# Scans, transposes and the residual add moved in a chunked gated linear attention kernel with FFN

## The chip, the cores and the metric

The kernel runs on the 8 cores of one Trainium2 chip. Every core works on its own 2048 of the 16384 tokens and exchanges nothing with the others. The time is the device time of the slowest core, in microseconds (us).

## The reference, cut to what matters

```python
x = x + attn(layernorm(x))          # 16 heads of 64, D = 1024, one sequence of 16384
x = x + ffn(layernorm(x))           # silu(x Wg) * (x Wu), then Wd; hidden 3072, int weights / 127

# attn:
q, k, v = heads(x Wq), heads(x Wk), heads(x Wv)
a = sigmoid(heads(x Wg))
h_t = a_t[:, None] * h_(t-1) + k_t[:, None] * v_t[None, :]      # 64 x 64 state of a head
y_t = q_t . h_t
return layernorm(y) Wo
```

The gates are smaller than one, so that a core starts its recurrence 256 tokens ahead of its own and needs no state from the core before it.

## The kernel before, in words

Two parts run one after the other on each core, with a barrier between them. The first is the attention, the second (from the barrier near line 758) the second layernorm and the FFN. The change touches only the first.

The attention goes over the tokens in groups: one warm-up group of 2 tiles of 128 tokens, then four groups of 4 tiles. A tile is two chunks of 64 tokens, and it is called a window (w) in the loop. Group by group three things are done.

- **Front units** (`prep_front`, lines 290 to 346): `emit_loads` loads x; `u_tile` (305) is the layernorm of one tile on ACT (11 activations, lines 256 to 282), then a DMA transpose of the tile into `s_xlnT`, issued from SP (312); `u_gblk` (322) is one eighth of the gate projection, 8 matmuls (329), then Exp and Ln on ACT (335, 339), which leave -log(a) in `s_S`. That is 13 units.
- **finish** (348 to 471): the V projection in 8 PSUM groups with a DVE cast each (369, 376); 64 prefix sums over chunks on DVE (391), 32 for the first four chunks and 32 for the last four, each lot followed by two activations over 2048 columns (401 writes `s_E`, the decays, 405 writes `s_Er`, their inverse); then the Q and K projections (434), whose evacuations on DVE multiply with `s_E` and `s_Er` (450). They use six PSUM banks in turn, beginning at bank 0 (`rp`, 422). The warm-up group has only four chunks and no Q.
- **emit_loop** (479 to 716): a DMA transpose of `s_kt` into `s_ktm` (482), then per chunk the products Q K (577) and K V (600), the masking (590) and the state update (615, 626), per window the output (653, 663), its casts to `s_y` (679), its DMA transpose (692), its layernorm statistics on ACT (`emit_yln`, again lines 256 to 275), and the output projection of the window before it (`emit_be_late`, 519): 16 matmuls (524) into the two banks `p_pp`, then for each half two DVE operations (538, 545) through `s_nL` and an addition to `s_xr` on POOL (549), then the store to `x2d` (555). The transposed y is written over `s_E`, whose columns of pair q = 2w and 2w+1 belong to window w.

What sets the order: every engine runs its queue in the order in which the program adds to it, and waits are on semaphore counts. While the loop of one group is written down, the front units of the next group are spliced in after each window:

```python
            if par == 1 and splice:
                sched = {4: [5, 0, 4, 4], 2: [7, 6]}[npair]
                for _ in range(min(sched[w], len(splice))):
                    splice.pop(0)()
```

So with four windows, the loads and the four layernorm tiles come after window 0, nothing after window 1, four gate units after window 2 and four after window 3. With two windows (warm-up) it is seven units and six.

## Time and profile before

| | us |
|---|---|
| runs, median (lowest to highest of 2) | 1518.07 (1518.06 to 1518.08) |
| the profiled execution, its own time | 1518.69 |
| its span on the slowest core (core 6) | 1517.2 |
| spans of the 8 cores | 1507.8 to 1517.2 |
| busy on core 6: PE, DVE, ACT, POOL | 925.5, 492.8, 329.7, 178.0 |

The span runs from the first to the last instruction of a core. On core 6 the weights arrive in the first 72 us, the attention lasts from there to the store that is issued at 860 us, and the rest is the second layernorm and the FFN. Busy time is summed over the whole span. PE is nearly full in the FFN, and in the attention all engines have gaps, so the question is which of them the others wait for. Rows call matmul PE, its weight loads PEld, VectorE DVE, ScalarE ACT, GpSimd POOL, SyncE SP; L391 is line 391 of the kernel before.

### The profile page before, as it was taken

How to read it: one execution, taken by the hardware profiler on the slowest of the kernel's cores; microseconds unless marked ns; L12 is line 12 of the kernel's file. 1: busy time of each engine (PE TensorE's matmuls, PEld its weight loads, DVE VectorE, ACT ScalarE, POOL GpSimd, SP SyncE). 2: the span in 40 equal slices, each digit the busy share in tenths (PEclk: the TensorE clock that was granted, in tenths of full speed). 3: DMA queues.
4: the chain of work that ended last, by engine and by line, in shares of the span. 5: the costliest groups of instructions: out<-in, count | busy, mean ns of one | idle time of the engine just before them, and what ended most of it. 6: DMA issues, size and time to landing. Idle time of an engine off the chain costs nothing.

```text
span 1517.2 us, 17821 instructions; the slowest of 8 cores (1507.8 to 1517.2 us)
## 1 busy us (share of the span) xinstructions
PE 925.5 (61%) x5812; PEld 444.9 (29%) x5892; DVE 492.8 (32%) x896; ACT 329.7 (22%) x686; POOL 178.0 (12%) x225
## 2 busy tenths in 40 slices
PE   0025384548263784548264300049999999999997
PEld 0003231323132332323132100014444444444443
DVE  0023244444545354534546344201222222210110
ACT  0032611372208401372203122101111111100000
POOL 2000000121002110121002200001110111101100
PEclk9967596669675886669676655569999999999999
DMA  9922100432015110431011255874433443403222
GB/s 144 156 42 66 42 1 1 81 94 63 14 35 124 53 42 1 95 81 63 14 35 48 81 120 131 153 99 43 42 32 39 42 42 30 55 29 112 99 95 97
DMA packets 144297, 99.98 MB, mean 66 GB/s; under 512 B 123344, under 2 KB 123344, under 8 KB 144208
## 3 DMA queue, kind: packets, MB, share of 16 engines
q0 software_dynamic: 72816, 81.02, 26.4%
q1 hardware_dynamic: 71392, 17.83, 6.2%
q8 instruction: 49, 0.80, 0.2%
q14 instruction: 40, 0.33, 0.1%
HBM read 93.86 MB, written 16.78 MB: 73 GB/s over the span
## 4 chain that ended last, share of the span: by engine, by line
PE 50%; DVE 15%; ACT 11%; DMA 11%; issue 5%; another core or an unknown queue 5%; POOL 1%; DVEq 1%; ACTq 0%; POOLq 0%; SPq 0%
PE p_d L883 11%; PE p_g L844 11%; PE p_u L857 11%; DVE s_nL L391 6%; DMA s_x2T<-s_a 5%; PE p_fr L329 4%; DMA s_wd<-wdi 3%; PE p_pp L434 2%; PE p_pp L524 2%; ACT s_nL L256 2%; ACT s_nL L259 2%; PE p_py L434 2%; DVE s_ht L615 2%; DVE s_y L679 2%
## 5 line engine op out<-in xcount | busy, mean ns | idle before, releaser
L844 PE MATMUL p_g<-s_x2T,s_wgu 128*128 128x512 bf16 x753 | 181.6, 381 | 156.2 <-DMA s_wgu<-wui 155.4
L857 PE MATMUL p_u<-s_x2T,s_wgu 128*128 128x512 bf16 x752 | 179.9, 379 | 0.8
L883 PE MATMUL p_d<-s_wd,s_hff 128*128 128x512 bf16 x753 | 165.1, 379 | 2.0 <-DVE s_hff L863 1.2
L863 DVE SCALAR_TENSOR_TENSOR s_hff<-p_u,s_act 128x512 bf16<-128x512 f32 x96 | 66.4, 692 | 291.9 <-PE p_u L857 262.1
L844 PEld LDWEIGHTS p_g<-s_x2T,s_wgu 128*128 128x128 bf16 x768 | 75.4, 98 | 247.2 <-issue 157.5
L850 ACT ACTIVATE s_act<-p_g 128x512 f32<-128x512 f32 x96 | 57.3, 597 | 270.1 <-PE p_g L844 270.1
L329 PE MATMUL p_fr<-s_xlnT,s_wg 128*128 128x512 bf16 (+1 forms) x318 | 74.2, 392 | 54.2 <-DMA s_xlnT<-s_xln 41.2
L391 DVE TENSOR_TENSOR_SCAN s_nL<-s_S 128x64 f32<-128x64 bf16 x288 | 89.7, 311 | 47.1 <-ACT s_Er L405 17.1
L524 PE MATMUL p_pp<-s_wo,s_E 128*128 128x512 bf16 x241 | 78.2, 493 | 41.1 <-ACT s_stats L273 32.5
L434 PE MATMUL p_pp<-s_xlnT,s_wq 128*128 128x512 bf16 x128 | 37.9, 463 | 105.8 <-DVE s_qt L450 105.8
L883 PEld LDWEIGHTS p_d<-s_wd,s_hff 128*128 128x128 bf16 x768 | 75.1, 98 | 92.0 <-issue 1.7
L857 PEld LDWEIGHTS p_u<-s_x2T,s_wgu 128*128 128x128 bf16 x768 | 75.2, 98 | 90.8 <-issue 0.3
L653 PE MATMUL p_py<-s_V,s_P 64*64 64x64 bf16 x256 | 29.2, 234 | 81.9 <-DVE s_P L590 81.9
L615 DVE TENSOR_TENSOR s_ht<-p_st,s_h 64x512 f32<-64x512 f32 x72 | 49.6, 689 | 56.6 <-PE p_st L600 49.0
L890 DVE TENSOR_TENSOR s_x<-s_x,p_d 128x1024 f32<-128x1024 f32 x16 | 19.6, 1222 | 148.1 <-PE p_d L883 148.1
L256 ACT ACTIVATE s_nL<-s_y 128x1024 f32<-128x1024 bf16 x16 | 16.9, 1057 | 228.2 <-DVE s_h L626 227.6
L401 ACT ACTIVATE s_E<-s_nL 128x2048 bf16<-128x2048 f32 x9 | 17.2, 1909 | 198.1 <-DVE s_nL L391 198.1
L329 PEld LDWEIGHTS p_fr<-s_xlnT,s_wg 128*128 128x128 bf16 x320 | 32.5, 105 | 94.2 <-issue 72.7
L506 POOL COPY s_VS<-s_V 64x1024 bf16<-64x1024 bf16 x16 | 16.6, 1040 | 370.8 <-PE p_py L663 281.6
L549 POOL TENSOR_TENSOR s_xr<-s_xr,s_nL 128x512 f32<-128x512 f32 x32 | 40.4, 1261 | 165.9 <-DVE s_nL L545 165.9
L679 DVE CAST s_y<-p_py 64x512 bf16<-64x512 f32 x64 | 44.1, 689 | 43.8 <-PE p_py L663 33.9
L538 DVE SCALAR_TENSOR_TENSOR s_nL<-p_pp,s_stats,s_bwB 128x512 f32<-128x512 f32 x32 | 24.0, 751 | 103.7 <-PE p_pp L524 70.8
(105 smaller groups left out, 1097.2 us busy)
## 6 DMA issues: line engine op xcount, KB each, us to landing
s_x<-x2d POOLq DMA_DIRECT2D x32, 512.0 KB, 4.7
s_x<-xs POOLq DMA_DIRECT2D x18, 512.0 KB, 4.5
s_xr<-xs POOLq DMA_DIRECT2D x16, 512.0 KB, 4.0
x2d<-s_xr POOLq DMA_DIRECT2D x16, 512.0 KB, 3.2
out<-s_x POOLq DMA_DIRECT2D x16, 512.0 KB, 3.0
s_wd<-wdi POOLq DMA_DIRECT2D x1, 6144.0 KB, 43.4
s_wgu<-wgi POOLq DMA_DIRECT2D x24, 256.0 KB, 4.3
s_wgu<-wui POOLq DMA_DIRECT2D x24, 256.0 KB, 5.3
```

Of the source, the lines that this page charges most:

```text
L256: O.add("s", lambda s: s.activation(s_nL[:, 1024:2048], src_ap, AF.Copy, accum_out=st(0)), wait=list(wait_src) + [(VE, init_ve)], inc=SE)
L329: O.add("t", lambda t, p=p, j=j, bank=bank: t.matmul(p_fr[bank][:, 0:ntok], s_wg[:, 1024 * j + TILE * p:1024 * j + TILE * (p + 1)], s_xlnT ...
L391: O.add("v", lambda e, cc=cc, p=p: e.tensor_tensor_scan(s_nL[:, 512 * (cc % 4) + C * p:512 * (cc % 4) + C * (p + 1)], s_S[:, 512 * p + C * ...
L434: ntok=ntok: t.matmul(bank6(bank, ntok), s_w[:, 1024 * j + TILE * p:1024 * j + TILE * (p + 1)], s_xlnT[:, 512 * j:512 * j + ntok], start=( ...
L524: O.add("t", lambda t, w=w, j=j, hf=hf: t.matmul(p_pp[hf][:], s_E[:, 512 * j + TILE * w:512 * j + TILE * (w + 1)], s_wo[:, 1024 * j + 512 ...
L615: O.add("v", lambda v, par=par, hp=hp, hs=hs: v.tensor_tensor(s_ht[64 * hp:64 * (hp + 1), :].rearrange("p (q o) -> p q o", o=C), p_st[64 * ...
L679: v.tensor_copy(s_y[64 * par2:64 * (par2 + 1), ysl:ysl + 1024].rearrange("p (q two o) -> p q two o", two=2, o=C)[:, :, hp, :], p_py[64 * h ...
L844: addD("t", lambda t, buf=buf, t4=t4, j=j, pb=pb: t.matmul(p_g[pb][:], s_wgu[buf][:, TILE * j:TILE * (j + 1)], s_x2T[:, 2048 * j + 512 * t ...
L850: addD("s", lambda s, pb=pb: s.activation(s_act2[:], p_g[pb][:], AF.Silu, scale=SCL), wait=[(TE, TE.n), (VE, hff_of.get(1 - pb, 0))], inc=SE)
L857: addD("t", lambda t, buf=buf, t4=t4, j=j, pb=pb: t.matmul(p_u[pb][:], s_wgu[buf][:, 1024 + TILE * j:1024 + TILE * (j + 1)], s_x2T[:, 2048 ...
L863: addD("v", lambda v, hc=hc, t4=t4, pb=pb: v.scalar_tensor_tensor(s_hff[:, 2048 * hc + 512 * t4:2048 * hc + 512 * (t4 + 1)], p_u[pb][:], S ...
L883: addD("t", lambda t, ts=ts, buf=buf, hf=hf, hcc=hcc: t.matmul(p_d[buf][:, 512 * hf:512 * (hf + 1)], s_hff[:, 2048 * hcc + TILE * ts:2048 ...
```

## The change

It makes six edits.

1. The four transposes of a group leave the layernorm units and become a unit of their own, `u_xt`, which waits once for the last layernorm and issues them one after the other.
2. The first 32 prefix sums of a group leave `finish` for a new last front unit, `u_scan0`, with their two activations. The one that writes `s_E` leaves out the columns of window 3, which are still in use by the old group, and `finish` writes them.
3. In `emit_be_late` the two DVE operations work in place in `p_pp` (PSUM) in place of `s_nL`, and the residual addition moves from POOL to DVE.
4. The transpose of `s_kt` becomes two, one for each half of the chunks; windows 0 and 1 wait for the first only.
5. There are 15 units now, and the table of how many are spliced in after each window is another.
6. The Q and K projections begin at bank 2.

```diff
                 G["ln1_se"][tt] = d
+            return run
+
+        def u_xt():
+            for tt in range(nt):
                 O.dma("sy", ST, lambda sy, tt=tt: sy.dma_start(
                     out=s_xlnT[:].rearrange("p (j q c) -> p j q c",
                                             j=8, q=4, c=TILE)[:, :, tt, :],
                     in_=s_xln[:, 1024 * tt:1024 * (tt + 1)].rearrange(
                         "p (j c) -> p j c", j=8),
                     transpose=True),
-                    wait=[(SE, d), (TE, G["qk_te"])])
-                xt_ep[tt] = O.close_epoch(ST)
-            return run
+                    wait=([(SE, SE.n), (TE, G["qk_te"])] if tt == 0 else ()))
+            ep = O.close_epoch(ST)
+            for tt in range(nt):
+                xt_ep[tt] = ep
...
-        units = [u_tile(tt) for tt in range(nt)] + [u_gblk(p) for p in range(8)]
-        units.insert(0, emit_loads)
+        def u_scan0():
+            sd = SE.n
+            first = True
+            for cc in range(min(4, nch)):
+                for p in range(8):
+                    O.add("v", lambda v, cc=cc, p=p: v.tensor_tensor_scan(
+                        s_nL[:, 512 * cc + C * p:512 * cc + C * (p + 1)],
+                        s_S[:, 512 * p + C * cc:512 * p + C * (cc + 1)],
+                        s_S[:, 512 * p + C * cc:512 * p + C * (cc + 1)],
+                        0.0, ALU.add, ALU.bypass),
+                        wait=([(SE, sd)] if first else ()))
+                    first = False
+            G["scan0_ve"] = VE.n
+            O.add("s", lambda s: s.activation(
+                s_E[:, 0:2048].rearrange("p (c q o) -> p c q o",
+                                         q=8, o=C)[:, :, 0:6, :],
+                s_nL[:, 0:2048].rearrange("p (c q o) -> p c q o",
+                                          q=8, o=C)[:, :, 0:6, :],
+                AF.Exp, scale=-1.0),
+                wait=[(VE, G["scan0_ve"]), (TE, G["e_wo_te2"])], inc=SE)
+            O.add("s", lambda s: s.activation(
+                s_Er[:, 0:2048], s_nL[:, 0:2048], AF.Exp, scale=1.0), inc=SE)
+            G["e0_done"] = SE.n
+
+        units = ([emit_loads] + [u_tile(tt) for tt in range(nt)] + [u_xt] +
+                 [u_gblk(p) for p in range(8)] + [u_scan0])
...
-            e_done = 0
-            for half in range(2 if nch > 4 else 1):
-                clo, chi = 4 * half, min(4 * (half + 1), nch)
+            O.add("s", lambda s, nch=nch: s.activation(
+                s_E[:, 0:512 * min(4, nch)].rearrange(
+                    "p (c q o) -> p c q o", q=8, o=C)[:, :, 6:8, :],
+                s_nL[:, 0:512 * min(4, nch)].rearrange(
+                    "p (c q o) -> p c q o", q=8, o=C)[:, :, 6:8, :],
+                AF.Exp, scale=-1.0),
+                wait=[(VE, G["scan0_ve"]), (TE, G["e_wo_te"]),
+                      (SE, G["e0_done"])], inc=SE)
+            e_done = SE.n
+            if nch > 4:
                 firstv = True
-                for cc in range(clo, chi):
+                for cc in range(4, nch):
                     for p in range(8):
                         O.add("v", lambda e, cc=cc, p=p: e.tensor_tensor_scan(
                             s_nL[:, 512 * (cc % 4) + C * p:512 * (cc % 4) + C * (p + 1)],
                             s_S[:, 512 * p + C * cc:512 * p + C * (cc + 1)],
                             s_S[:, 512 * p + C * cc:512 * p + C * (cc + 1)],
                             0.0, ALU.add, ALU.bypass),
-                            wait=([(SE, s_done if half == 0 else 0),
-                                   (SE, 0 if half == 0 else e_done)]
-                                  if firstv else ()))
+                            wait=([(SE, e_done)] if firstv else ()))
                         firstv = False
...
+                O.add("s", lambda s: s.activation(
+                    s_E[:, 2048:4096], s_nL[:, 0:2048], AF.Exp, scale=-1.0),
+                    wait=[(VE, scan_done)], inc=SE)
+                O.add("s", lambda s: s.activation(
+                    s_Er[:, 2048:4096], s_nL[:, 0:2048], AF.Exp, scale=1.0),
+                    inc=SE)
                 e_done = SE.n
...
-            rp = [0]
+            rp = [2]
...
+        half_cols = 512 * nch // 2
+        O.dma("sy", KT, lambda sy, half_cols=half_cols: sy.dma_start(
+            out=s_ktm[:, 0:half_cols].rearrange("p (m c) -> p m c", c=TILE),
+            in_=s_kt[:, 0:half_cols].rearrange("p (m c) -> p m c", c=TILE),
             transpose=True),
             wait=[(VE, FR["qk_done"]), (TE, G["st_last"])])
-        ktm_ep = O.close_epoch(KT)
+        ktm_ep0 = O.close_epoch(KT)
+        O.dma("sy", KT, lambda sy, half_cols=half_cols: sy.dma_start(
+            out=s_ktm[:, half_cols:2 * half_cols].rearrange(
+                "p (m c) -> p m c", c=TILE),
+            in_=s_kt[:, half_cols:2 * half_cols].rearrange(
+                "p (m c) -> p m c", c=TILE),
+            transpose=True))
+        ktm_ep1 = O.close_epoch(KT)
...
                 O.add("v", lambda v, hf=hf, sl=sl, r_ap=r_ap:
                       v.scalar_tensor_tensor(
-                          s_nL[:, 0:512], p_pp[hf][:], r_ap, s_bwB[:, sl],
+                          p_pp[hf][:], p_pp[hf][:], r_ap, s_bwB[:, sl],
                           ALU.mult, ALU.add),
-                      wait=([(TE, TE.n), (SE, yst[w]), (GE, GE.n)] if hf == 0
-                            else [(GE, GE.n)]),
+                      wait=([(TE, TE.n), (SE, yst[w])] if hf == 0 else ()),
                       inc=VE)
-                O.add("v", lambda v, sl=sl, nrm_ap=nrm_ap:
+                O.add("v", lambda v, hf=hf, sl=sl, nrm_ap=nrm_ap:
                       v.scalar_tensor_tensor(
-                          s_nL[:, 512:1024], s_wsB[:, sl], nrm_ap,
-                          s_nL[:, 0:512], ALU.mult, ALU.add),
+                          p_pp[hf][:], s_wsB[:, sl], nrm_ap,
+                          p_pp[hf][:], ALU.mult, ALU.add),
                       inc=VE)
-                O.add("g", lambda g_, sl=sl, xsl=xsl: g_.tensor_add(
+                O.add("v", lambda v, hf=hf, sl=sl, xsl=xsl: v.tensor_add(
                     s_xr[:, xsl + sl.start:xsl + sl.stop],
                     s_xr[:, xsl + sl.start:xsl + sl.stop],
-                    s_nL[:, 512:1024]),
-                    wait=[(GX, xr_ep[w]), (VE, VE.n)], inc=GE)
+                    p_pp[hf][:]),
+                    wait=([(GX, xr_ep[w])] if hf == 0 else ()), inc=VE)
...
-                wait=[(VE, VE.n), (GE, GE.n)])
+                wait=[(VE, VE.n)])
...
-                      wait=([(KT, ktm_ep), (VE, pstu[par])] if h == 0 else ()),
+                      wait=([(KT, ktm_ep0 if w < (nch + 3) // 4 else ktm_ep1),
+                             (VE, pstu[par])] if h == 0 else ()),
...
             if par == 1 and splice:
-                sched = {4: [5, 0, 4, 4], 2: [7, 6]}[npair]
+                sched = {4: [6, 4, 4, 9], 2: [7, 8]}[npair]
                 for _ in range(min(sched[w], len(splice))):
                     splice.pop(0)()
```

How the queues stand after it, first on PE, around the end of window 1 and the start of window 2 in the loop of the first full group. `p_pp<-s_wo,s_E` is the output projection of window 0, `p_fr<-s_xlnT,s_wg` the gate units of the next group, `p_py<-s_qt,s_kt` and `p_st<-s_V,s_ktm` the first products of window 2. Before:

```order
L663 MATMUL p_py<-s_h,s_qt 64x64
L524 MATMUL p_pp<-s_wo,s_E 128x512 x16
L577 MATMUL p_py<-s_qt,s_kt 64x64 x16
L600 MATMUL p_st<-s_V,s_ktm 64x64 x16
L577 MATMUL p_py<-s_qt,s_kt 64x64 x16
L600 MATMUL p_st<-s_V,s_ktm 64x64 x16
```

and with the change:

```order
L707 MATMUL p_py<-s_h,s_qt 64x64
L567 MATMUL p_pp<-s_wo,s_E 128x512 x16
L336 MATMUL p_fr<-s_xlnT,s_wg 128x512 x32
L620 MATMUL p_py<-s_qt,s_kt 64x64 x16
L643 MATMUL p_st<-s_V,s_ktm 64x64 x16
L620 MATMUL p_py<-s_qt,s_kt 64x64 x16
L643 MATMUL p_st<-s_V,s_ktm 64x64 x16
```

Four gate units (32 matmuls) now stand ahead of window 2; four more stand ahead of window 3 as before, and those that stood ahead of the last output projection are gone from there.

On DVE, from the last output cast of that loop (window 3) to the first evacuation of Q. Before:

```order
L679 CAST s_y<-p_py 64x8x64 x4
L615 TENSOR_TENSOR s_ht<-p_st,s_h 64x512 x2
L626 TENSOR_TENSOR s_h<-s_ht,s_ec 128x512
L538 SCALAR_TENSOR_TENSOR s_nL<-p_pp,s_stats,s_bwB 128x512
...
L376 CAST s_V<-p_py 128x512 x2
L376 CAST s_V<-p_fr 128x512 x2
L391 SCALAR_TENSOR_TENSOR s_nL<-s_S 128x64 x64
L409 CAST s_ec<-s_E 128x64
L450 TENSOR_TENSOR s_qt<-p_pp,s_E 128x512 x2
```

and with the change:

```order
L659 TENSOR_TENSOR s_ht<-p_st,s_h 64x512 x2
L670 TENSOR_TENSOR s_h<-s_ht,s_ec 128x512
L582 SCALAR_TENSOR_TENSOR p_pp<-p_pp,s_stats,s_bwB 128x512
...
L592 TENSOR_TENSOR s_xr<-s_xr,p_pp 128x512
L357 SCALAR_TENSOR_TENSOR s_nL<-s_S 128x64 x32
L582 SCALAR_TENSOR_TENSOR p_pp<-p_pp,s_stats,s_bwB 128x512
...
L407 CAST s_V<-p_fr 128x512 x2
L429 SCALAR_TENSOR_TENSOR s_nL<-s_S 128x64 x32
L444 CAST s_ec<-s_E 128x64
```

The first 32 prefix sums (L357) now stand between the residual work of window 2 and that of window 3, ahead of all eight V casts; the other 32 (L429) stay behind the casts.

On SP, the transposes of the same loop. Before:

```order
L482 DMA_TRANSPOSE s_ktm<-s_kt 128x32x128
L692 DMA_TRANSPOSE s_E<-s_y 128x8x128
L312 DMA_TRANSPOSE s_xlnT<-s_xln 128x8x128 x4
L692 DMA_TRANSPOSE s_E<-s_y 128x8x128 x3
L482 DMA_TRANSPOSE s_ktm<-s_kt 128x32x128
```

and with the change:

```order
L518 DMA_TRANSPOSE s_ktm<-s_kt 128x16x128
L524 DMA_TRANSPOSE s_ktm<-s_kt 128x16x128
L736 DMA_TRANSPOSE s_E<-s_y 128x8x128
L318 DMA_TRANSPOSE s_xlnT<-s_xln 128x8x128 x4
L736 DMA_TRANSPOSE s_E<-s_y 128x8x128 x3
```

The order is the same but for the split of `s_ktm`; what differs is that the first of the four x transposes now waits for the last of the four layernorms, where each waited for its own before.

## Rows read from the trace of the kernel before

**Rows 1.** Chain of waits, core 6, 275 to 443 us: start us, us, what.
```profile
275.83 0.92 PE p_st L600 x14
...
318.02 1.25 ACT s_xln L282
...
324.16 5.65 PE p_pp L524 x15
329.81 7.06 PE p_fr L329 x32
...
348.89 1.16 ACT s_nL L256 x2
...
360.87 0.43 PE p_pp L524 x2
...
371.14 0.70 DVE s_V L376
...
437.26 5.50 DMA s_ktm<-s_kt
```
**Rows 2.** DVE in order of time, 380 to 412 us, with idle time ahead and its releaser.
```profile
380.08 13.94 DVE L391 TENSOR_TENSOR_SCAN s_nL<-s_S 128x64 f32<-128x64 bf16 x32
398.31 1.87 DVE L391 TENSOR_TENSOR_SCAN s_nL<-s_S 128x64 f32<-128x64 bf16 x5 [4.28 <-ACT s_Er L405]
400.65 10.56 DVE L391 TENSOR_TENSOR_SCAN s_nL<-s_S 128x64 f32<-128x64 bf16 x27 [0.47 <-DVE s_nL L391]
```
**Rows 3.** SP transposes of x and of kt, by line; x2T from the DMA list.
```profile
L312 SPq DMA_TRANSPOSE s_xlnT<-s_xln x18: 1232/1233/1307, 103.7 to 661.0; - x18
DMA to landing us min/median/max: 2.7/2.7/6.3
...
L482 SPq DMA_TRANSPOSE s_ktm<-s_kt x5: 1607/3982/4058, 157.0 to 778.7; - x5
DMA to landing us min/median/max: 3.7/5.5/5.6
...
s_x2T<-s_a SPq DMA_TRANSPOSE x16, 5.2
```
**Rows 4.** Groups by line: busy us, mean ns, idle before and its releasers.
```profile
L538 DVE SCALAR_TENSOR_TENSOR s_nL<-p_pp,s_stats,s_bwB 128x512 f32<-128x512 f32 x32 | 24.0, 751 | 103.7 <-PE p_pp L524 70.8 <-POOL s_xr L549 26.3 <-POOL s_VS L510 5.0
L545 DVE SCALAR_TENSOR_TENSOR s_nL<-s_wsB,s_stats,s_nL 128x512 f32<-128x512 bf16 x32 | 24.0, 751 | 3.3
L615 DVE TENSOR_TENSOR s_ht<-p_st,s_h 64x512 f32<-64x512 f32 x72 | 49.6, 689 | 56.6 <-PE p_st L600 49.0 <-DVE s_ht L615 0.9
```
**Rows 5.** PE in order of time, two stretches behind a wait for ACT.
```profile
355.57 5.30 PE L329 MATMUL p_fr<-s_xlnT,s_wg 128*128 128x512 bf16 x16 [4.21 <-ACT s_S L339]
...
699.17 3.61 PE L329 MATMUL p_fr<-s_xlnT,s_wg 128*128 128x512 bf16 x16 [3.65 <-ACT s_S L339]
```
**Rows 6.** Chain of waits, core 6, warm-up group, 125 to 214 us.
```profile
125.75 1.03 PE p_fr L329 x8
...
134.29 0.70 DVE s_V L376
...
151.76 1.16 ACT s_nL L256 x2
...
177.91 2.72 DMA s_xlnT<-s_xln
...
181.47 5.32 PE p_fr L329 x15
...
198.59 0.86 PE p_py L369 x4
...
213.77 0.89 DVE s_nL L391
```
**Rows 7.** Chain of waits, core 6, end of the attention.
```profile
853.26 0.76 DVE s_nL L538
...
860.25 3.52 DMA x2d<-s_xr
```

More of the change, by code:

```diff
@@ L240, in build_program @@
              fr_ve={},
+             e_wo_te2=0,
+             scan0_ve=0, e0_done=0,
              yt_slot={},
@@ L309, in run @@
                               s_xln[:, 1024 * tt:1024 * (tt + 1)],
-                              64 + 16 * tt, [(SX, ep), (ST, xt_ep.get(tt, 0))])
+                              64 + 16 * tt, [(SX, ep), (ST, xt_ep.get(0, 0))])
                 G["ln1_se"][tt] = d
+            return run
+        def u_xt():
+            for tt in range(nt):
                 O.dma("sy", ST, lambda sy, tt=tt: sy.dma_start(
@@ L395, in finish @@
                             0.0, ALU.add, ALU.bypass),
-                            wait=([(SE, s_done if half == 0 else 0),
-                                   (SE, 0 if half == 0 else e_done)]
-                                  if firstv else ()))
+                            wait=([(SE, e_done)] if firstv else ()))
                         firstv = False
                 scan_done = VE.n
-                O.add("s", lambda s, clo=clo, chi=chi: s.activation(
-                    s_E[:, 512 * clo:512 * chi],
-                    s_nL[:, 0:512 * (chi - clo)], AF.Exp, scale=-1.0),
-                    wait=[(VE, scan_done), (TE, G["e_wo_te"])], inc=SE)
-                O.add("s", lambda s, clo=clo, chi=chi: s.activation(
-                    s_Er[:, 512 * clo:512 * chi],
-                    s_nL[:, 0:512 * (chi - clo)], AF.Exp, scale=1.0), inc=SE)
+                O.add("s", lambda s: s.activation(
[4 more added lines that the diff above has]
+                    inc=SE)
                 e_done = SE.n
@@ L481, in emit_loop @@
         gp2 = FR["gp2"]
-        O.dma("sy", KT, lambda sy, nch=nch: sy.dma_start(
-            out=s_ktm[:, 0:512 * nch].rearrange("p (m c) -> p m c", c=TILE),
-            in_=s_kt[:, 0:512 * nch].rearrange("p (m c) -> p m c", c=TILE),
+        half_cols = 512 * nch // 2
+        O.dma("sy", KT, lambda sy, half_cols=half_cols: sy.dma_start(
+            out=s_ktm[:, 0:half_cols].rearrange("p (m c) -> p m c", c=TILE),
+            in_=s_kt[:, 0:half_cols].rearrange("p (m c) -> p m c", c=TILE),
             transpose=True),
             wait=[(VE, FR["qk_done"]), (TE, G["st_last"])])
-        ktm_ep = O.close_epoch(KT)
+        ktm_ep0 = O.close_epoch(KT)
[6 more added lines that the diff above has]
+        ktm_ep1 = O.close_epoch(KT)
         yt_eps = {}
@@ L530, in emit_be_late @@
                         inc=(TE if (j == 7 and hf == 1) else None))
+            G["e_wo_te2"] = G["e_wo_te"]
             G["e_wo_te"] = TE.n
```

## The prediction

> **What bounds the kernel now.** I read the granted clocks and spans of the cores first: they lie within 10 us of each other, and core 6, the slowest, is the one profiled. Then the chain of waits, from the first weights to the FFN, because busy time says nothing in a stage in which every engine has gaps. The change touches only the attention, and there the chain repeats itself group by group, so I took one full period of the first full group and then looked up the lengths in the timeline of each engine.
>
> The period runs from the landing of the transposed `s_kt` (the first K V product, 275.8) to the next such landing (437.26 + 5.50 = 442.8): 167 us [rows 1]. What the reader is to see in it, in order: ACT works through four layernorm tiles until 318.02 + 1.25 = 319.3. Window 2 has no part in this chain, because all of it runs beside those layernorms. Then PE does the projection of window 1 and four gate units (324.16 to 336.9), window 3 follows, and its statistics start on ACT at 348.89, 12.0 after its first matmul. ACT has to finish them before it can serve the last four gate units, so the last output projection starts at 360.87, again 12.0 later. The V casts start at 371.14; then come 32 prefix sums, two activations, 32 prefix sums, two activations, and Q and K.
>
> The price of these pieces: the first 32 prefix sums take 13.94, the second 1.87 + 0.47 + 10.56 = 12.9, and DVE waits 4.3 for a pair of activations between them [rows 2]. From the end of the second pair (411.2 + 4.3 = 415.5) to the transpose at 437.26 it is 21.8 [rows 1, 2]. So the two lots and one pair of activations are 31 of 167 us, and nothing lies beside them but the first six groups of Q and K.
>
> **The moved prefix sums and the new table.** These two go together. In one sum for the period of the first full group, with the landing of `s_kt` put at 275.8 as before:
>
> The start is unchanged: the loads, the statistics of window 0 and four layernorms end at 319.3 [rows 1]. The four transposes of x are now all issued behind that. One takes SP 1.23 to issue and lands 2.7 after its issue [rows 3], so the last lands 3 x 1.23 + 2.7 = 6.4 later, at 325.7. Before, three of them had landed by then. Four gate units follow on PE: 7.06 for 32 matmuls when PE is warm, and 2.0 more after a long wait, because 15 matmuls took 5.65 at 324.16 behind a wait and 16 took 3.61 elsewhere [rows 1, 5]. That gives 334.8. Only now can window 2 start, since PE takes its queue in order and the gate units wait for the transposes. This is the point that the whole forecast turns on. The table in the loop no longer leaves window 1 empty, and window 2 comes out from under the layernorms.
>
> Window 2 to its statistics: 12.0, so 346.8. The statistics and the four gate units that hang on ACT behind them: 12.0, so window 3 starts at 358.8. Window 3: 12.0, so 370.8. Before, the same point was 348.9, so the period is 21.9 late there.
>
> Now the gain. No gate units are left behind window 3. DVE does the residual work of window 2 (5.0, worked out below): 375.8. Then the 32 moved prefix sums; I take 12.9, the lot without POOL's copies beside it: 388.7. Their activations run on ACT beside what follows and cost nothing: a pair takes 4.3, a third small one under 1, and the next sums come 15 us later. The last output projection and the first four V groups run on PE beside the sums. But all that DVE owes to them waits in its queue: the residual work of window 3, 5.0, 393.7. The first V cast, 0.8, frees a bank. The other four V groups need 32 matmuls, 7.06 warm, 9.1 behind a long wait, and a last cast of 0.8: 404.4. The second lot of sums has POOL's copies beside it now, 13.9: 418.3. The activations, 4.3: 422.6. Q and K, 21.8: 444.4. The first half of the transposed `s_kt` lands 3.7 later, as the two-tile transpose of the warm-up does [rows 3]: 448.1. Against 442.8 that is 5.3 slower in each period, and there are three with a successor: 15.9.
>
> Of the bounds: the V groups are 2.0 less per group if PE stays warm. The statistics with gate units were short by 1.7 where 16 matmuls took 3.61 in place of 5.30 [rows 5]. The four transposes were 5.5 if they moved as the one large transpose of `s_kt` [rows 3]. Low end for a period: 5.3 - 2.0 - 2.0 - 1.7 - 0.9 = -1.3. High end: the transposes with 6.3 for the last [rows 3], 3.6 more, and 1 for the operations in PSUM: 9.9.
>
> On the 2.0: 16 matmuls took 5.30 behind 4.21 of waiting, but 3.61 behind 3.65 [rows 5]. The change splits V, which ran in one piece, by a wait of about 7 us, and so I take those groups as slow. The Trainium skill has a rule for it, "TensorE: Matmul & The Clock Gate", section "Why this matters for your kernels": leave no gaps between bursts of matmuls, since a gap returns PE to the lower of its two clocks. By that rule the sum stays as it is; the trace agrees in one of its two rows, and what the other would give is the warm rival below.
>
> **The warm-up group.** The first preparation has two tiles. Its last gate unit left PE at 126.8, the V casts ended at 135.0, and ACT was free for the next layernorms at 151.76, which is 16.7 after the casts [rows 6]. Now the sums do not wait for the casts. I put their start at 130.0: 126.8, 1.2 for the second transpose, 0.8 for a slower landing beside the loads of x, and 1.2 for Exp and Ln. The layernorms then start at 146.8, 4.9 earlier. The transposes land 3.7 later than one did (6.4 against 2.7), so the gate units start at 181.47 - 4.9 + 3.7 = 180.3. Up to the V groups they take 17.1 as before (198.59 - 181.47): 197.4. Exp and Ln 1.4, the moved sums 12.9, a cast 0.8, V 9.1, a cast 0.8, sums 13.9, activations 4.3, Q and K 21.8, the half transpose 3.7: 266.1. Before, it was 275.8 [rows 1]. Gain 9.7 (its own range 6 to 14, for warm V groups on the one side and a slow first landing on the other).
>
> **The residual work.** Before, DVE did four operations of 0.75 and waited 26.3 / 16 = 1.64 for POOL in the middle [rows 4]. With gaps of 0.1 that is 5.0. Now there are six: four of 0.75 and two of 0.69, the mean of an addition with a PSUM operand [rows 4], with gaps 5.0. So nothing in the loop, but the store at the end of the attention no longer waits for POOL: from 853.26 to 860.25 were 7.0 [rows 7], now 5.0 and 0.7 to issue, gain 1.3. No row shows a DVE operation that writes PSUM. Its bounds are 0.69, and 0.95 as a guess a quarter above the nearest row (L538); I take 0.75.
>
> The Trainium skill speaks against this edit: "VectorE: DVE Perf Modes", in the section on the TRN2 errata, gives a PSUM source a larger fixed cost than an SBUF source, 120 against 58 cycles, an estimate of 0.06 us per operation. The trace does not agree: L538 reads PSUM, L545 reads SBUF alone, and both take 751 ns [rows 4]. By the rule it would be 0.06 x 2 x 7 = about 1 us over the operations on the path; by the rows nothing.
>
> **The other edits.** The split of `s_kt` is in the sums above (5.5 to 3.7); its second half lands long before window 2 and before SP gets the first y. Beginning at bank 2 costs nothing, because six groups of Q and K are filled ahead in either case. The order in which the x tiles are freed does not change.
>
> **Sum**, against the profiled execution's 1518.7: + 15.9 - 9.7 - 1.3 = + 4.9, so 1523.6. The median of the runs lies 0.6 under it: 1523.
>
> **Rivals.** *Window 2 stays hidden.* If the gate units behind window 1 did not hold PE, window 3 would end at 348.9 as now, and the sums would come at once: 348.9 + 5.0 + 12.9 + 5.0 + 0.8 + 9.1 + 0.8 + 13.9 + 4.3 + 21.8 + 3.7 = 426.2, which is 16.6 less per period. Three periods, warm-up and end: 1518.1 - 49.8 - 11.0 = 1457. For it: 31 us of sums and activations stand alone in each period. Against it: PE's queue, in which the 32 matmuls stand ahead of window 2. It needs something that I have not seen, so 0.10.
>
> *PE stays warm.* All as forecast, but V and the gate units run at the full clock: 4 x 2.0 + 3 x 2.0 = 14 less, 1509. For it: 3.61 behind a wait of 3.65. Against it: 5.30 behind 4.21, and the new wait is about 7 [rows 5]. 0.20.
>
> *The transposes in a row are slow.* The transposes of the second layernorm land after 5.2 and not 2.7 [rows 3]. If four issued together took 5.2 each, 20.8 in place of 6.4, all four groups that prepare a successor would be 14.4 later: 1523 + 58 = 1581. It decides (over 2%) from 3.2 each. Against it: four tiles of `s_kt` in one transpose land in 5.5, and x2T moves beside large loads. 0.06.
>
> **How the numbers follow.** The forecast has 0.64. Its time is the prediction. The range is to hold 8 in 10: the low ends of three periods and the warm-up at its best give 1518.1 - 3.9 - 14 - 1.3 = 1499; the high ends, with the warm-up at its worst, 1518.1 + 29.7 - 6 - 1.3 = 1540. The cores differ among themselves by 9.4 us in the same program, and any of them can be the slowest after the change, so I widen this to 1497 and 1548. The rivals at 1457 and 1581 stay outside. About 2%, 30 us, is what a measurement of this kernel can tell from no change. Faster by more is the first rival, 0.10; slower by more the third, 0.06 and 0.01 for sums of small costs; the rest, 0.83, lies within.
>
> **What would show it.** In the profile of the changed kernel: PE waiting for the x transposes ahead of the gate units behind window 1, the first products of window 2 some 59 us after the landing of `s_kt`, DVE's residual work of window 3 directly behind 32 prefix sums, a PE gap of about 7 us in the middle of V, one pair of activations instead of two on the chain, and periods of about 172 us. The forecast is wrong if window 2 runs beside the layernorms still, if the periods are under 160 or over 182, or if an operation in PSUM takes over 1 us.

## The result, and the profile after

The changed kernel takes 1536.4 us (median of 11 runs, lowest 1531.31) against 1520.01 for the kernel before (10 runs beside it). The ratio is 1.0115 with a 95% interval of 1.0095 to 1.0135: slower by 1.2%, less than the 2% that the forecast took for a clear difference, though the interval is clear of 1. Some executions of any of these kernels (here one of the 11 and four of the 10) run 2 to 9% longer, with some cores at a lower clock; they count in the medians, but every ratio compares the means of the others. The kernel before was measured anew beside each set of experiments, with medians of 1513.37 beside the first four, 1520.06 beside the next four and 1520.15 beside the last two, so the experiments are to be compared by their ratios and not by their times. The profiled execution took 1532.92 against 1518.69, so 14.2 us of the difference can be looked for in the two traces.

The head of the page of the changed kernel. The line of each core follows, from the view of the cores: its span and the mean granted clock of TensorE.

```profile
span 1531.4 us, 17799 instructions; the slowest of 8 cores (1518.5 to 1531.4 us)
...
PE 951.1 (62%) x5892; PEld 447.5 (29%) x5892; DVE 513.9 (34%) x928; ACT 330.7 (22%) x691; POOL 136.9 (9%) x193
...
core 0: 1525.1 us, clock 0.817
...
core 3: 1531.4 us, clock 0.812
...
core 6: 1530.8 us, clock 0.806
```

POOL is 41 us less busy than before, DVE 21 us more: that is the residual addition, which changed engines. Neither difference reaches the time, since both engines have gaps on every side. The chain of waits is what counts. Here is that of the loop of the first full group on core 3, with the Q and K of that group, made at the end of the warm-up, ahead of it; the columns are start, length and what.

```profile
244.18 5.78 PE p_py L469 x16
249.97 4.20 PE p_fr L469 x16
254.17 4.20 PE p_pp L469 x16
258.37 4.20 PE p_py L469 x16
262.57 4.21 PE p_fr L469 x16
...
267.89 3.73 DMA s_ktm<-s_kt
...
313.86 1.25 ACT s_xln L284
315.27 1.22 SPq L318
...
319.17 2.85 DMA s_xlnT<-s_xln
322.47 9.16 PE p_fr L336 x32
...
350.64 5.12 PE p_fr L336 x16
...
392.31 6.46 PE p_py L400 x16
398.77 3.47 PE p_fr L400 x16
417.33 1.92 ACT s_E L437
419.34 1.92 ACT s_Er L440
422.57 5.00 PE p_py L469 x16
427.57 3.45 PE p_fr L469 x16
...
442.50 3.73 DMA s_ktm<-s_kt
```

In [rows 1] the four layernorms were followed by the output projection of window 1 and four gate units, and window 3 came directly behind. Now four transposes in a row (315.27, two left out here, and the landing of the last at 319.17) stand between the layernorms and the gate units, and a second lot of gate units (350.64) stands in the same chain 28 us later: windows 2 and 3 are both in it now. PE in order of time shows where they begin, by their first 16 products Q K (L620).

```profile
322.47 9.16 PE L336 MATMUL p_fr<-s_xlnT,s_wg 128*128 128x512 bf16 x32 [27.18 <-DMA s_xlnT<-s_xln]
331.56 0.44 PE L620 MATMUL p_py<-s_qt,s_kt 64*64 64x64 bf16 x16
...
350.64 5.12 PE L336 MATMUL p_fr<-s_xlnT,s_wg 128*128 128x512 bf16 x16 [4.60 <-ACT s_S L346]
355.70 0.44 PE L620 MATMUL p_py<-s_qt,s_kt 64*64 64x64 bf16 x16
```

PE stands still for 27.18 us in front of the gate units. Window 2 starts 331.56 - 271.62 = 59.9 after the landing of `s_kt` (267.89 + 3.73), window 3 another 24.1 later. On the other side, this is what DVE does with the moved prefix sums:

```profile
373.82 12.52 DVE L357 TENSOR_TENSOR_SCAN s_nL<-s_S 128x64 f32<-128x64 bf16 x32 [0.37 <-ACT s_stats L277]
386.44 0.76 DVE L582 SCALAR_TENSOR_TENSOR p_pp<-p_pp,s_stats,s_bwB 128x512 f32<-128x512 f32 x1
...
391.47 1.48 DVE L407 CAST s_V<-p_py 128x512 bf16<-128x512 f32 x2
...
403.26 13.93 DVE L429 TENSOR_TENSOR_SCAN s_nL<-s_S 128x64 f32<-128x64 bf16 x32
```

The residual work of window 3 starts 0.1 after the sums, the first V cast comes directly behind it, and only one pair of activations (417.33 to 421.26) is left in the chain, where [rows 2] showed a second one.

The period of a group, from one issue of the `s_kt` transpose to the next, on three cores. "First landing" is how the landing of `s_kt` in the first full group moved, and the last column is the move of the whole span.

| core | periods before | periods after | three together | first landing | span |
|---|---|---|---|---|---|
| 0 | 167.3, 174.3, 167.1 | 174.5, 174.2, 177.3 | +17.3 | -6.5 | +9.3 |
| 3 | 167.2, 170.0, 167.5 | 174.6, 176.1, 177.4 | +23.4 | -2.2 | +20.5 |
| 6 | 167.2, 174.3, 167.2 | 177.7, 177.5, 177.6 | +24.1 | -8.4 | +13.6 |

### The profile page after: what moved, and what is told of

The parts are those of the page before. It is cut to its first block, busy times and chain, and to the rows that moved or that the text cites. A ratio compares the mean times of both kernels' runs of the same rounds, so it can differ in the third digit from the quotient of the medians.

```text
span 1531.4 us, 17799 instructions; the slowest of 8 cores (1518.5 to 1531.4 us)
## 1 busy us (share of the span) xinstructions
PE 951.1 (62%) x5892; PEld 447.5 (29%) x5892; DVE 513.9 (34%) x928; ACT 330.7 (22%) x691; POOL 136.9 (9%) x193
## 4 chain that ended last, share of the span: by engine, by line
PE 49%; DVE 17%; ACT 11%; DMA 11%; issue 5%; another core or an unknown queue 5%; SPq 1%; DVEq 1%; ACTq 0%; POOL 0%; POOLq 0%
PE p_g L888 11%; PE p_u L901 11%; PE p_d L927 11%; PE p_fr L336 5%; DMA s_x2T<-s_a 4%; DVE s_nL L357 3%; DMA s_wd<-wdi 3%; DVE s_nL L429 3%; PE p_py L469 2%; DVE s_ht L659 2%; DVE s_y L723 2%; ACT s_nL L261 2%; ACT s_nL L258 2%; PE p_fr L469 2%
## 5 line engine op out<-in xcount | busy, mean ns | idle before, releaser
L336 PE MATMUL p_fr<-s_xlnT,s_wg 128*128 128x512 bf16 (+1 forms) x320 | 83.3, 425 | 143.3 <-DMA s_xlnT<-s_xln 128.5
L888 PEld LDWEIGHTS p_g<-s_x2T,s_wgu 128*128 128x128 bf16 x768 | 75.4, 98 | 243.9 <-issue 154.3
L336 PEld LDWEIGHTS p_fr<-s_xlnT,s_wg 128*128 128x128 bf16 x320 | 34.5, 112 | 190.7 <-issue 174.6
L357 DVE TENSOR_TENSOR_SCAN s_nL<-s_S 128x64 f32<-128x64 bf16 x160 | 46.7, 292 | 62.3 <-ACT s_S L346 44.5
L697 PE MATMUL p_py<-s_V,s_P 64*64 64x64 bf16 x256 | 28.8, 232 | 61.2 <-DVE s_P L633 61.2
L633 DVE TENSOR_TENSOR s_P<-p_py,s_mask 128x512 bf16<-128x512 f32 x32 | 22.1, 691 | 122.4 <-PE p_py L620 120.1
L469 PE MATMUL p_py<-s_xlnT,s_wq 128*128 128x512 bf16 x128 | 38.8, 472 | 38.0 <-DVE s_qt L485 38.0
L400 PE MATMUL p_py<-s_wv,s_xlnT 128*128 128x512 bf16 x144 | 43.0, 466 | 26.5 <-DVE s_V L407 26.5
L549 POOL COPY s_VS<-s_V 64x1024 bf16<-64x1024 bf16 x16 | 17.1, 1069 | 414.0 <-PE p_py L707 306.6
L183 PE MATMUL p_pp<-s_wo,s_betT 128*1 128x512 bf16 x16 | 6.3, 581 | 71.8 <-DMA s_onec<-ones_c 71.8
```

What stands on the lines that cost most here:

```text
L336: O.add("t", lambda t, p=p, j=j, bank=bank: t.matmul(p_fr[bank][:, 0:ntok], s_wg[:, 1024 * j + TILE * p:1024 * j + TILE * (p + 1)], s_xlnT ...
L357: O.add("v", lambda v, cc=cc, p=p: v.tensor_tensor_scan(s_nL[:, 512 * cc + C * p:512 * cc + C * (p + 1)], s_S[:, 512 * p + C * cc:512 * p ...
L469: ntok=ntok: t.matmul(bank6(bank, ntok), s_w[:, 1024 * j + TILE * p:1024 * j + TILE * (p + 1)], s_xlnT[:, 512 * j:512 * j + ntok], start=( ...
L888: addD("t", lambda t, buf=buf, t4=t4, j=j, pb=pb: t.matmul(p_g[pb][:], s_wgu[buf][:, TILE * j:TILE * (j + 1)], s_x2T[:, 2048 * j + 512 * t ...
```

## The experiments

The theory: window 2 used to run beside the layernorms, and the gate units that the new table puts behind window 1 pull it out, at a price larger than what the moved prefix sums bring; the transposes at the end of the layernorms cost a little on top. The main rival: it is not the table, but one of the other five edits (the sums ahead of the V casts, work in PSUM, the transposes) that costs.

**The gate units of window 1 put behind window 2**, in the changed kernel.

```diff
-                sched = {4: [6, 4, 4, 9], 2: [7, 8]}[npair]
+                sched = {4: [6, 0, 8, 1], 2: [7, 8]}[npair]
```

> The changed kernel with one table entry other: 6, 0, 8, 1 in place of 6, 4, 4, 9, so that window 2 stands ahead of all eight gate units on PE again. Theory (window 2 came out from under the layernorms, and that is what cost): P(2) starts beside the layernorms, the eight gate units run in one piece behind the output projection of window 1, window 3 follows at about 75 us after the issue of the kt transpose (88 in the changed kernel), periods about 161 us in place of 174 to 178, total about 1497 (1490 to 1505). Rival (the prefix sums ahead of the V casts are what costs): periods stay above 170 and the total above 1525.

Measured: 1492.97, ratio to the kernel before 0.9861 (0.9845 to 0.9878). One line of numbers turns 1.2% slower into 1.4% faster. PE in order of time on core 7, its slowest, whose `s_kt` transpose was issued at 263.98:

```profile
291.31 0.44 PE L620 MATMUL p_py<-s_qt,s_kt 64*64 64x64 bf16 x16
...
319.70 5.50 PE L567 MATMUL p_pp<-s_wo,s_E 128*128 128x512 bf16 x16 [16.00 <-DMA s_E<-s_y]
325.04 14.44 PE L336 MATMUL p_fr<-s_xlnT,s_wg 128*128 128x512 bf16 x64
339.41 0.44 PE L620 MATMUL p_py<-s_qt,s_kt 64*64 64x64 bf16 x16
```

Window 2 starts at 291.31, while ACT is still in the layernorms, and all eight gate units go through in one piece ahead of window 3, which starts 75.4 after the issue, against 87.8 in the changed kernel (355.70 - 267.89). The periods are 162.1, 162.6 and 163.5.

**The kernel before, with its second lot of gate units behind window 1.** Nothing else of the change is in it.

```diff
-                sched = {4: [5, 0, 4, 4], 2: [7, 6]}[npair]
+                sched = {4: [5, 4, 4, 0], 2: [7, 6]}[npair]
```

> The kernel before with one table entry other: 5, 4, 4, 0 in place of 5, 0, 4, 4, everything else as before. Theory (exposing window 2 costs by itself): window 2 starts about 62 us after the issue of the kt transpose and window 3 24 later, periods about 180 in place of 167, total about 1558 (1545 to 1568). Rival (the table costs nothing and the loss is elsewhere): 1518.

Measured: 1558.97, ratio 1.0305 (1.0291 to 1.032), periods 181.4, 183.7 and 181.4. PE in order of time, core 7:

```profile
322.28 8.63 PE L329 MATMUL p_fr<-s_xlnT,s_wg 128*128 128x512 bf16 x32 [22.93 <-ACT s_stats L263]
330.85 0.44 PE L577 MATMUL p_py<-s_qt,s_kt 64*64 64x64 bf16 x16
...
356.52 0.44 PE L577 MATMUL p_py<-s_qt,s_kt 64*64 64x64 bf16 x16
```

The picture of the changed kernel: windows 2 and 3 start 61.2 and 86.9 after the issue at 269.64. The table alone costs 3%, with the sums, the transposes and the residual untouched, although the last four gate units no longer stand behind window 3. So the two runs agree from both sides that the table costs, and in each it costs more than the whole loss of the change.

**The split of the `s_kt` transpose alone**, the change's fourth edit in the kernel before.

```diff
-                      wait=([(KT, ktm_ep), (VE, pstu[par])] if h == 0 else ()),
+                      wait=([(KT, ktm_ep0 if w < (nch + 3) // 4 else ktm_ep1),
+                             (VE, pstu[par])] if h == 0 else ()),
```

> The kernel before with only the transpose of kt split in two. Theory: the first half lands 3.7 after its issue in place of 5.5, in four groups on the path, total 1518 - 7 = 1511 (1509 to 1515). Rival (the second half or the y transposes behind it on SP give it back): 1518.

Measured: 1506.41, ratio 0.9955 (0.9943 to 0.9968), 6.8 less over four full groups, near the 7 that four landings after 3.7 in place of 5.5 give.

**The residual work in PSUM and on DVE alone**, the third edit.

```diff
-                          s_nL[:, 0:512], p_pp[hf][:], r_ap, s_bwB[:, sl],
+                          p_pp[hf][:], p_pp[hf][:], r_ap, s_bwB[:, sl],
...
-                O.add("g", lambda g_, sl=sl, xsl=xsl: g_.tensor_add(
+                O.add("v", lambda v, hf=hf, sl=sl, xsl=xsl: v.tensor_add(
```

> The kernel before with only the residual work moved (two operations in place in PSUM, the addition on DVE in place of POOL). Theory: the six operations take what four and the wait for POOL took, so within 2 us of 1518 and perhaps 1 under it; each operation in PSUM 0.75. Rival (PSUM as a destination is slower, or the matmuls into p_pp wait longer for the banks): each operation over 0.9 and 1523 or more.

Measured: 1513.37, ratio 1.0000 (0.999 to 1.001). The groups by line show that the engine no longer waits for POOL, and what the operations in PSUM take (busy, mean ns, then the idle time before them and its releasers):

```profile
L538 DVE SCALAR_TENSOR_TENSOR p_pp<-p_pp,s_stats,s_bwB 128x512 f32<-128x512 f32 x32 | 24.3, 758 | 81.2 <-PE p_pp L524 78.1 <-DVE s_xr L548 0.5 <-DVE s_h L625 0.2
L544 DVE SCALAR_TENSOR_TENSOR p_pp<-s_wsB,s_stats,p_pp 128x512 f32<-128x512 bf16 x32 | 24.2, 755 | 3.3
L548 DVE TENSOR_TENSOR s_xr<-s_xr,p_pp 128x512 f32<-128x512 f32 x32 | 22.0, 687 | 3.3
```

26.3 us of waiting for POOL [rows 4] went, 22.0 of additions came, and the time did not move: the residual work of a window takes DVE as long as before.

**The x transposes after the last layernorm alone**, the first edit in the kernel before, the table as it was (with one more unit in front).

```diff
-        units = [u_tile(tt) for tt in range(nt)] + [u_gblk(p) for p in range(8)]
-        units.insert(0, emit_loads)
+        units = ([emit_loads] + [u_tile(tt) for tt in range(nt)] + [u_xt] +
+                 [u_gblk(p) for p in range(8)])
...
-                sched = {4: [5, 0, 4, 4], 2: [7, 6]}[npair]
+                sched = {4: [6, 0, 4, 4], 2: [8, 6]}[npair]
```

> The kernel before with only the x transposes moved behind the last layernorm of a group (the unit u_xt), gate units where they were. Theory (this edit costs by itself): the y transpose of window 1 now lands about 8 us behind the last layernorm in place of 5, so the output projection of window 1 and all behind it are 3 later in three groups, and the warm-up group, whose gate units wait for x itself, 4 to 5 later; ratio to before about 1.010 (1.007 to 1.013). Rival (the transposes overlap and cost nothing): 1.000.

Measured: 1538.91, ratio 1.012 (1.0089 to 1.0152), the second loss in the change. SP in order of time, core 1:

```profile
321.45 5.18 SPq L316 DMA_TRANSPOSE s_xlnT<-s_xln  x4
326.78 4.07 SPq L697 DMA_TRANSPOSE s_E<-s_y  x2
```

The four hold SP for 5.18, and the transposes of y that the next output projection waits for stand behind them.

**The x transposes back in the layernorm units, with the gate units behind window 2.** This takes both suspected losses out of the changed kernel.

```diff
-        units = ([emit_loads] + [u_tile(tt) for tt in range(nt)] + [u_xt] +
+        units = ([emit_loads] + [u_tile(tt) for tt in range(nt)] +
                  [u_gblk(p) for p in range(8)] + [u_scan0])
...
-                sched = {4: [6, 4, 4, 9], 2: [7, 8]}[npair]
+                sched = {4: [5, 0, 8, 1], 2: [7, 7]}[npair]
```

> The kernel of t1 with the x transposes back in the layernorm units (table 5, 0, 8, 1). Theory: the cost of the transposes comes off, 3 us in three groups and 5 in the warm-up, so about 15 less than t1, ratio to before about 0.977 (0.974 to 0.980). Rival (they cost nothing here): 0.986 as t1.

Measured: 1481.29, ratio 0.9758 (0.9734 to 0.9781).

**The second sums ahead of the last four V groups**, on top of that. The changed kernel's DVE waits for PE in the middle of V and then does 13.93 us of sums that could have filled the wait. Here the last four V casts follow the sums, and cover the activations as well; Q and K begin at bank 0 again.

```diff
-            for tt in range(nt):
+            def v_tile(tts):
+              for tt in tts:
                 for hf in range(2):
...
+            v_tile(range(2))
...
                 scan_done = VE.n
+                v_tile(range(2, nt))
...
-            rp = [2]
+            rp = [0]
```

> The kernel of t6, and the second 32 prefix sums stand on DVE ahead of the last four V casts in place of behind them, Q and K beginning at bank 0. Theory (the wait of PE and DVE on each other in the middle of V is 7 to 8 us in every group): the last four V groups run beside the prefix sums, only two groups of Q and K are filled ahead; 5 to 7 less in four groups, ratio to before about 0.960 (0.956 to 0.966). Rival (the four Q and K groups that are no longer filled ahead eat it): 0.977 as t6.

Measured: 1455.98, ratio 0.9566 (0.9527 to 0.9606). This beats both kernels, by 4.3% the one before. DVE in order of time, core 2:

```profile
367.29 1.49 DVE L403 CAST s_V<-p_py 128x512 bf16<-128x512 f32 x2
...
370.46 2.66 DVE L424 TENSOR_TENSOR_SCAN s_nL<-s_S 128x64 f32<-128x64 bf16 x7
373.58 9.77 DVE L424 TENSOR_TENSOR_SCAN s_nL<-s_S 128x64 f32<-128x64 bf16 x25 [0.46 <-DVE s_nL L424]
383.46 1.49 DVE L403 CAST s_V<-p_py 128x512 bf16<-128x512 f32 x2
...
387.58 0.31 DVE L442 CAST s_ec<-s_E 128x64 f32<-128x64 bf16 x1 [1.05 <-ACT s_Er L436]
```

From the first V cast to the cast of `s_ec` it is 20.3, where the changed kernel had 30.0 (391.47 to 421.42) and the run before this one 29.9: the waits of 5.84 between the V casts (1.58, 2.20 and twice 1.03) are gone, and that for the activations is down from 4.23 to 1.05. The periods are 153.8, 150.3 and 150.2.

**The moved sums alone in the kernel before**, with the residual on DVE (which costs nothing, as shown), because the sums need `s_nL` for themselves.

```diff
+        units = ([emit_loads] + [u_tile(tt) for tt in range(nt)] +
+                 [u_gblk(p) for p in range(8)] + [u_scan0])
...
-                sched = {4: [5, 0, 4, 4], 2: [7, 6]}[npair]
+                sched = {4: [5, 0, 4, 5], 2: [7, 7]}[npair]
```

> The kernel before with the first 32 prefix sums moved ahead of the V casts and the residual work on DVE (without which they cannot move), table 5, 0, 4, 5: gate units, x transposes and kt transpose as before. Theory (moving the sums is a gain if window 2 stays hidden): the first pair of activations leaves the chain and the sums lie beside the last output projection and V; 6 to 7 less per period and 12 in the warm-up, ratio to before about 0.980 (0.976 to 0.985). Rival (V casts held behind the sums cost what the moved sums save): 1.000.

Measured: 1493.92, ratio 0.9833 (0.9798 to 0.9868). Four gate units still follow window 3 here, and DVE has to wait for them before the sums, as its order of time on core 2 shows:

```profile
355.94 12.53 DVE L352 TENSOR_TENSOR_SCAN s_nL<-s_S 128x64 f32<-128x64 bf16 x32 [8.80 <-ACT s_S L341]
```

**The same V order in the changed kernel itself**, its table and transposes as they are. The edit is the diff of the run with 1455.98.

> The changed kernel, and the second 32 prefix sums stand ahead of the last four V casts, Q and K beginning at bank 0. Theory (V casts and V matmuls waiting for each other behind the moved sums cost 5 to 7 in each of four groups, whatever the table): about 26 less than the changed kernel, ratio to before about 0.994 (0.988 to 0.999). Rival (that wait counts only where window 2 is hidden): 1.0115 as the changed kernel.

Measured: 1509.65, ratio 0.9922 (0.9892 to 0.9953). The table's and the transposes' losses are still in it (periods 172.6, 169.6, 172.5), and it is faster than the kernel before.

**The x transposes back in the layernorm units, the table as in the change.**

```diff
-                sched = {4: [6, 4, 4, 9], 2: [7, 8]}[npair]
+                sched = {4: [5, 4, 4, 9], 2: [6, 8]}[npair]
```

> The changed kernel with the x transposes back in the layernorm units, table 5, 4, 4, 9 and 6, 8. Theory (here the gate units and window 2 wait for the last transpose, so its whole delay of 7.1 against 2.8 counts): 4.3 less in four groups, about 17 to 18 less than the changed kernel, ratio to before about 1.000 (0.997 to 1.003). Rival (the transposes cost 3 a group as in t5): about 1.003.

Measured: 1526.56, ratio 1.0018 (0.9987 to 1.0048). The interval holds what either theory expected, so it doesn't tell them apart. What it shows is that the transposes cost the changed kernel about 1% (1.0115 to 1.0018).

Put together: the split brings 0.45%, the moved sums 1.7% where window 2 stays hidden, the residual nothing; the transposes cost 1.2%, the table 2.6% (1.0115 / 0.9861). Multiplied this gives 0.9955 x 1.000 x 0.9833 x 1.012 x 1.0258 = 1.0162, against 1.0115 measured. The difference of 0.5% is no larger than what the intervals of the five factors add up to, so the pieces explain the whole within the noise. One reason why they need not multiply exactly is the 8.80 above: where all eight gate units are done before window 3, as in the changed kernel, DVE is idle for only 0.37 ahead of the moved sums. The sixth edit, Q and K beginning at bank 2, was not run by itself.

## Why the prediction was right, and where its size was off

The mechanism and its direction were right, the size was not: forecast 1523 with 0.64 on a small loss, measured 1536.4. The forecast's loss was 4.9, the two profiled executions are 14.2 apart, nearly three times as much. That 1536.4 lies in the range of 1497 to 1548 owes something to its width, which held a gain of 21 as well as a loss of 30; what carries the forecast is the table of steps below, and not the total. By the steps of the prediction, for the first full group of core 3, counted from the landing of `s_kt`:

| step | forecast | measured |
|---|---|---|
| layernorms end | 43.5 | 43.5 |
| gate units start | 49.9 | 50.9 |
| window 2 | 59.0 | 59.9 |
| window 3 | 83.0 | 84.1 |
| moved sums | 100.0 | 102.2 |
| first V cast | 117.9 | 119.9 |
| second sums | 128.6 | 131.6 |
| next landing | 172.3 | 174.6 |

**Window 2 comes out from under the layernorms.** Right, in place and size. The forecast called it the point on which all turns, and the runs with 1492.97 and 1558.97 show it from both sides. The rival *window 2 stays hidden* falls as a forecast of this kernel; its price of 1457 was not reached either: 1492.97 is that kernel with the transposes still late and 1481.29 without that, since all eight gate units then stand ahead of window 3 (75.4 after the issue, as shown above), which the rival's sum left at its old place. 1455.98 took another edit.

**The four transposes.** Mis-sized by 1.0 per group, 7.4 where 6.4 was taken. SP issued them every 1.30 (315.27 to 319.17) and not every 1.23, the last landed after 2.85 and not 2.7 [rows 3], and the hand-overs, 0.16 in front and 0.45 between the landing and PE (322.02 to 322.47), had been left out. The rival *transposes in a row are slow* needed 3.2 each, and falls at 1.8. But that the edit costs 1.2% by itself was not said in the prediction, which had it as one term of a sum.

**The moved sums.** 18.1 behind the start of window 3, where 12.0 and 5.0 had been put: the residual work began after 12.8 (368.53), and DVE then waited 0.37 for ACT, which its line above shows. The sums took 12.52 against 12.9, the second lot 13.93 against 13.9.

**V behind a wait.** Taken as slow, and it was. V's second half waits 6.21 for DVE, then 16 matmuls take 6.46 at a granted clock of 0.55 (392.4 to 398.7), and the next 16 take 3.47 at 1.00. *PE stays warm* falls: that rival read 3.61 behind 3.65 [rows 5]. The forecast took 9.1 for 32; it was 9.93. The clock rule of the Trainium skill ("TensorE: Matmul & The Clock Gate", section "Why this matters for your kernels") had the sign right: a gap puts the next burst back to the lower clock.

**The residual work.** 758 and 754 ns in PSUM where 0.75 was taken. The price that the Trainium skill gives for a PSUM source ("VectorE: DVE Perf Modes", the TRN2 errata) does not show in these operations: with source and destination in PSUM, 7 ns more than SBUF alone. The gain of 1.3 came in its place and was lost just ahead of it. From the first of the last residual operations to the issue of the store it is 7.0 before [rows 7] and 5.6 after (870.69 to 876.29 on core 6). But last landing to last store is 76.1 before (784.2 to 860.3) and 76.3 after (800.0 to 876.3). The step that failed is that everything ahead of that residual work was taken as unchanged. PE in order of time at the last output projection, core 6, before and after:

```profile
847.79 5.16 PE L524 MATMUL p_pp<-s_wo,s_E 128*128 128x512 bf16 x16 [5.43 <-DVE s_nL L545]
```

```profile
863.83 6.26 PE L567 MATMUL p_pp<-s_wo,s_E 128*128 128x512 bf16 x16 [6.04 <-DVE s_xr L592]
```

The same 16 matmuls take 1.1 longer, and from their start to DVE's next operation it is 6.9 (863.83 to 870.69) in place of 5.5 (847.79 to 853.26), which gives the 1.4 back. That DVE works in the banks of `p_pp` for longer is not it: PE waits for the addition now and for the second operation before, but the matmuls start 5.08 behind the first operation of DVE (858.75) where it was 5.00 (842.79). The wait shows as 0.6 longer mainly because the matmuls before it ended sooner (4.57 in place of 5.11). On all eight cores of the changed kernel these 16 take 6.2 to 6.4 behind waits of 5.9 to 6.1; in the kernel before seven cores have 5.1 to 5.2 behind 5.3 to 5.5, and core 4 has 6.12 behind 6.15 without the edit. But the kernel before with only the residual work moved has 5.4 behind 6.9, so the length of the wait alone does not settle it, and the cause stays open.

**The warm-up.** The term that was furthest off: forecast 9.7, with 6 to 14 as its range; measured 6.5, 2.2 and 8.4 on the three cores. The steps up to the gate units were right on core 3 too: they started at 179.61, where 180.3 had been worked out. Behind that, PE ran at the granted clock of 0.81 there:

```profile
179.61 3.57 PE p_fr L336 x8
184.32 14.82 PE p_fr L336 x56
```

The gate units took 19.3 (to the V group at 198.95) and not 17.1, and Q and K 24.5 (243.35 to 267.89) and not 21.8, at 4.20 for 16 matmuls, four times in a row in the chain further up, where the later group has 3.45. Together that is 4.9 of the 5.5 by which the landing on core 3 (271.6) missed the forecast (266.1). The other 2.0 of its shortfall of 7.5 is the baseline: in the kernel before core 3 landed at 273.9, where the forecast started from core 6's 275.8. Core 6, at 1.00 from 184 to 199 us, landed at 267.2. So what the sum lacked is a third value of the clock; it knew only two.

**The period taken as one number.** The forecast put 5.3 on each of three periods. Where no Q and K ran at the third value it was 7.2 (core 0, 167.3 to 174.5), 1.9 more than forecast; the table for core 3 has 2.3 more, of which 1.0 is the transposes, 1.1 the moved sums and 1.0 V, less 0.7 behind them. The third period was 10 longer on all three cores. On core 0 it is 2.8 longer than the first, and 1.7 of that are there when the moved sums start: the 16 gate matmuls ahead of window 3 take 6.55 (at 696.95) in place of 5.30 (at 347.34). The rest comes in pauses of 0.46 and 0.47 inside the two lots of sums (at 727.98 and 761.73) and 0.4 in V; what causes these is open.

**The sum, in the two profiled cores.** 1532.92 - 1523.6 = 9.3 over the forecast. The first landing was 271.6 against 266.1, 5.5 of it. The three periods were 528.1 against 508.7 + 15.9 = 524.6, 3.5. The last 0.3 lies behind the last landing. The baseline of this sum is core 6, whose second period was 174.3 and not 167.2, so part of the loss was in the kernel before already; compared core with core the spans grew by 9.3, 20.5 and 13.6.

## What to carry to other kernels

Before work is moved into an empty place of a queue, ask what the empty place was hiding: here window 2 of the old group ran beside the new group's layernorms only because nothing behind window 1 waited for them, and four gate units in that place cost 2.6%, more than the gain of 1.7% for which room was made. A sum by steps of one period found here what the change pulls into the chain, each step within 3 us, but its total was a difference of large terms and came out three times too small; each edit timed alone tells what to keep (here the split and the sums) and what to drop (the table and the late transposes). Then look at the new chain for waits of an engine whose next item depends on none of it: 13.93 us of sums behind a wait of 5.84 was worth 2% in either version.

## What the runs showed of the hardware

**The granted clock goes to 0.81 in some busy stretches of the attention, on two neighbouring cores of a die while the other two keep more.** PE did 16 matmuls of 512 columns in 3.45 in most places, and in 4.20 in some, 1.22 times as long, with no wait ahead. The windows of 533 to 541 us of the kernel before show it in V of the second period. The columns are the window, its length, the busy time of PE, PEld, DVE, ACT and POOL (each with its number of instructions), the granted clock, DMA share and GB/s; the four rows are cores 1, 2, 5 and 6.

```profile
533.00:541.00 8.00, 8.00 (x32) 3.27 (x31) 4.30 (x7) 0.00 (x0) 3.58 (x4) 0.81 0.00 1
...
533.00:541.00 8.00, 7.26 (x35) 3.14 (x34) 4.30 (x7) 0.00 (x0) 3.63 (x4) 1.00 0.07 28
...
533.00:541.00 8.00, 7.26 (x34) 3.17 (x33) 3.93 (x6) 0.00 (x0) 3.04 (x3) 1.00 0.01 2
...
533.00:541.00 8.00, 8.00 (x32) 3.36 (x31) 3.69 (x5) 0.00 (x0) 2.75 (x3) 0.81 0.01 2
```

Cores 0, 1, 6 and 7 have 0.81 in this window, cores 2 to 5 have 1.00, at the same work. In the changed kernel it is cores 2 and 3 that have 0.81 from 250 to 262 us, with 1.00 on the other six, and cores 6 and 7 from 422 to 440. The forecast knew only a full and a lower clock. This third value makes up the 174.3 of cores 0 and 6 against the 167.7 of cores 2 and 4 in the same period: from 590 to 605 us, in Q and K, cores 0 and 6 have 0.80 and 0.78, cores 2 and 4 1.00 and 0.99. The Trainium skill ("TensorE: Matmul & The Clock Gate", section "Seeing it yourself", the note on the peak-current limiter) knows this third value, 13/16 of the full clock, and says that it takes a whole die once a third core on it does dense matmuls. The 0.81 agrees with that; that it takes the die does not, since cores 0 and 1 differ from 2 and 3 in both kernels, with all four of them at matmuls (7.3 to 8.0 of 8.0 us). Nor do dense matmuls alone bring it: in the FFN (1000 to 1400 us of the kernel before) PE is busy for 389 to 399 of 400 us on every core, at a granted clock of 0.99 to 1.00. What brings it in the attention, and why it picks a pair, was not tested.

**A hop to another engine and back took as long as doing the work in place.** POOL's addition of 1261 ns and the wait of 26.3 us for it in sum were removed, and DVE got 22.0 us of additions in their place. From the first operation of DVE on a window's residual to the last it is 4.85 before (842.79 to 847.64) and 4.93 after (858.75 to 863.68), and the time stayed within 0.1%. So this does not show that a hop is free, but that here it was no longer than what replaced it.
